# Two expert layers: ScalarE and VectorE written out for all turns, with columns read in place from the tables

**Trace summary.** The page is one execution under the profiler, slowest core; times in us unless marked ns, Lnnn a source line. Parts: engine busy times, 40 slices in busy tenths (PEclk is TensorE's granted clock), DMA queues, the critical chain, the costliest instruction groups (busy, mean ns, idle before and its releaser), DMA issues. The chain is left out here.

```text
span 1621.7 us, 38380 instructions
## 1 busy us (share of the span) xinstructions
PE 1397.3 (86%) x11898; PEld 939.7 (58%) x11898; DVE 1223.5 (75%) x2825; ACT 1160.4 (72%) x2631; POOL 863.3 (53%) x1140
## 2 busy tenths in 40 slices
PE   5999869999999999978991599999977707999998
PEld 2445434445445445434440499999933307999997
DVE  5777588888888888837866677777778585777776
ACT  5788527777777777767873488888746606888886
POOL 4688635445445445443435477777423106777772
PEclk9999859999999999999995699999979858999999
DMA  5022211111111111000116133222201131323332
GB/s 161 30 75 85 74 35 45 41 44 44 40 45 43 40 44 44 19 2 20 34 39 204 46 58 68 54 52 53 51 14 40 53 104 40 85 66 69 75 81 52
DMA packets 127646, 91.92 MB, mean 57 GB/s; under 512 B 18800, under 2 KB 121008, under 8 KB 127536
## 3 DMA queue, kind: packets, MB, share of 16 engines
q1 hardware_dynamic: 110128, 69.47, 15.0%
q0 software_dynamic: 17408, 20.99, 6.7%
HBM read 55.26 MB, written 35.13 MB: 56 GB/s over the span
## 5 line engine op out<-in xcount | busy, mean ns | idle before, releaser
L837 DVE TENSOR_REDUCE negmax<-s 128x2 f32<-128x1024 f32 (+3 forms) x384 | 389.3, 1044 | 55.3 <-PE s L822 47.6
L1051 ACT ACTIVATE at_p<-at_x_ps 128x512 f32<-128x512 f32 x640 | 355.3, 596 | 100.6 <-PE at_x_ps L935 96.1
L1374 POOL DMA_INDIRECT e_x_in<-xn,e_rows x256 | 269.3, 1052 | 171.7 <-issue 87.2
L1106 POOL TENSOR_SCALAR_AFFINE_SELECT at_p<-at_p 128x256 f32<-128x256 f32 (+1 forms) x448 | 190.4, 439 | 246.0 <-ACT at_p L1051 245.8
L1528 DVE TENSOR_TENSOR e_hid_lo<-e_hid,e_hid_hi 128x512 fp32r<-128x512 f32 x256 | 175.6, 691 | 86.0 <-ACT e_hid_hi L1481 84.8
L935 PE MATMUL at_x_ps<-qr,kr 50*128 50x512 bf16 (+3 forms) x1024 | 221.2, 304 | 20.3 <-ACT at_p L1051 11.3
L816 PE MATMUL s<-kr,qr 48*128 48x512 bf16 (+3 forms) x1024 | 176.8, 311 | 11.8 <-DVE negmax L837 7.2
L1480 ACT ACTIVATE e_hid<-e_h_ps 128x512 f32<-128x512 f32 x256 | 157.4, 615 | 32.0 <-PE e_h_ps L1420 31.8
L951 PE MATMUL at_o_ps<-at_p,at_va 128*32 128x512 f32 (+3 forms) x2048 | 178.1, 443 | 0.0
L1481 ACT ACTIVATE e_hid_hi<-e_h_ps 128x512 fp32r<-128x512 f32 x256 | 158.5, 619 | 0.0
L935 PEld LDWEIGHTS at_x_ps<-qr,kr 50*128 50x128 bf16 x1024 | 66.5, 94 | 157.0 <-ACT at_p L1051 143.4
(11 more groups left out here) (217 smaller groups left out, 3325.0 us busy)
## 6 DMA issues: line engine op xcount, KB each, us to landing
sums<-xres SPq DMA_DIRECT2D x32, 256.0 KB
xres<-sums SPq DMA_DIRECT2D x32, 256.0 KB, 2.9
qr<-q_parts SPq DMA_DIRECT2D x128, 48.0 KB
kr<-k_parts SPq DMA_DIRECT2D x128, 48.0 KB
xres<-in_x_dram SPq DMA_DIRECT2D x8, 512.0 KB, 8.3
qr<-q_parts SPq DMA_DIRECT2D x128, 32.0 KB
xn<-m_n_xhat SPq DMA_DIRECT2D x16, 256.0 KB, 2.3
e_x_in<-xn,e_rows POOLq DMA_INDIRECT x256, 2.7
```

The lines of the kernel that those rows point to most:

```text
L837: self.nc.vector.tensor_reduce(out, scored, AX.X, ALU.max, negate=True).then_inc(self.s_read, 1)
L1051: a.activation(p_sb[g % 2][:, i, :], x_ps[i % 2][:], ACT.Exp, scale=SCALE).then_inc(x_read, 1)
L1106: sel = gp.affine_select(out=part, in_=part, compare_op=ALU.is_ge, fill=0.0, base=0, pattern=[[0, n] for n in part.shape[1:-1]] + [[1, P]] ...
L1374: nc.gpsimd.indirect_dma_start(out=x_in[k][u][:], out_offset=None, in_=xn_dram, in_offset=bass.IndirectOffsetOnAxis(ap=rows[:, at:at + 1], ...
```

**Timings so far.**

- median of 3 runs: 1619.36 us
- profiled execution, its span: 1621.7 us
- PE busy: 1397.3 us, 86% of the span
- DVE busy: 1223.5 us, 75%
- ACT busy: 1160.4 us, 72%
- POOL busy: 863.3 us, 53%
- instructions: 38380
- DMA: 91.92 MB, mean 57 GB/s

**Task.**

```python
def _L1_ffn_ref(x, gate_w, w1, w2):
    NUM_EXPERTS = 8
    EXPERT_CAPACITY = 2.0
    n, t, d = x.shape
    e = gate_w.shape[0]
    k = int(EXPERT_CAPACITY * t / e)
    scores = jnp.einsum('ntd,ed->nte', x, gate_w)
    probs = jax.nn.softmax(scores, axis=-1)
    g, m = jax.lax.top_k(probs.transpose(0, 2, 1), k)
    batch_idx = jnp.arange(n)[:, None, None]
    xin = x[batch_idx, m]
    h = jnp.einsum('nekd,edf->nekf', xin, w1)
    h = jax.nn.gelu(h, approximate=False)
    h = jnp.einsum('nekf,efd->nekd', h, w2)
    out_tok = g[..., None] * h
    out = jnp.zeros((n, t, d), dtype=x.dtype).at[batch_idx, m].add(out_tok)
    return out
...
x = x + 0.5 * _L1_ffn_ref(_layernorm(x, axis=-1), ...)
x = x + _L1_attn_ref(_layernorm(x, axis=-1), ...)
x = x + 0.5 * _L1_ffn_ref(_layernorm(x, axis=-1), ...)
```

**Change tried.** ScalarE and VectorE run all 8 turns written out (`slots`); TensorE keeps its loop (now `looped`). As the turn is then a number known when the program is built, both read the column of weights or places directly from the table as the operand of one value per partition. The copies of columns, their tiles, their semaphore `cols_done` and the waits for it go.

```diff
--- before.py
+++ after.py
@@ -1300,7 +1300,7 @@
 
         local, rows, weight = choose_tokens(nc, lambda n, sh, d: tmp.enter_context(nc.sbuf_tensor(n, sh, d)), sem, h, probs, name,
                                             keep_rows, weights)
-        loc_c, wgt_c = two("loc_c", [K, U], F32), two("wgt_c", [K, U], F32)
+        column = lambda table, i, k, u: table[:, (i * U + u) * E + k:(i * U + u) * E + k + 1]
         x_in = [[t(f"x_in{k}{u}", [K, D], F32) for u in range(U)] for k in range(S)]
         x_hi, x_lo = two("x_hi", [D, N]), two("x_lo", [D, N])
         hid = two("hid", [P, HC, N], F32)
@@ -1316,7 +1316,7 @@
         gathered = [[s(f"gathered{k}{u}") for u in range(U)] for k in range(S)]
         scattered = {k: [s(f"scattered{k}{u}") for u in range(U)] for k in BY_DMA}
         reloaded = [s(f"reloaded{u}") for u in range(U)]
-        cols_done, hot_done = s("cols_done"), s("hot_done")
+        hot_done = s("hot_done")
         t_full, xh_done, xl_done, h_full, gelu_done, hl_done = (
             s("t_full"), s("xh_done"), s("xl_done"), s("h_full"), s("gelu_done"), s("hl_done"))
         yt_full, yt_read, y_full, yh_done, yl_done, returned = (
@@ -1324,7 +1324,17 @@
         acc_read, o_full, x_added, stored = s("acc_read"), s("o_full"), s("x_added"), s("stored")
         whole = lambda a: a.bitcast(F32)
 
-        def slots(eng, slot, between=None):
+        def slots(slot, between=None):
+
+            for i in range(TU):
+                for k in range(S):
+                    slot(i, k)
+            for k in range(S - 1):
+                slot(TU, k)
+                if between is not None:
+                    between(k)
+
+        def looped(eng, slot):
 
             for k in range(S):
                 slot(0, k)
@@ -1333,8 +1343,6 @@
                     slot(r + 1, k)
             for k in range(S - 1):
                 slot(TU, k)
-                if between is not None:
-                    between(k)
 
         def step_at(i, k, stage):
 
@@ -1462,7 +1470,7 @@
                             after(pe, x_added, turn * U + u)
                             transpose_chunks(pe, o_ps, acc_sb[u], h["ident"]).then_inc(o_full, 1)
 
-                slots(pe, slot)
+                looped(pe, slot)
 
             @block.scalar
             def _(act):
@@ -1483,35 +1491,24 @@
                 def copy_y(i, k, q):
                     act.wait_ge(yt_full, q + 1)
                     a.activation(y_t[k % 2][:], yt_ps[:], ACT.Copy).then_inc(yt_read, 1)
-
-                def columns(i, k, q):
-
-                    after(act, yl_done, q - 1)
-                    hots = len([x for x in BY_PE if x <= k - 2]) if k >= 2 else len([x for x in BY_PE if x <= k - 2 + S]) - len(BY_PE)
-                    after(act, hot_done, i * len(BY_PE) + hots)
-                    for src, dst in ((local, loc_c), (weight, wgt_c)):
-                        of_turn = src[:, bass.ds(i * U * E, U * E)].rearrange("p (u e) -> p e u", u=U)
-                        a.activation(dst[k % 2][:], of_turn[:, k], ACT.Copy).then_inc(cols_done, 1)
 
                 def weigh(i, k, q):
                     if k in BY_DMA:
                         return
                     act.wait_ge(y_full, q + 1)
-
-                    act.wait_ge(cols_done, q * 2 + 2)
                     for u in range(U):
-                        y = a.activation(y_hi[k % 2][:, u, :], y_ps[:, u, :], ACT.Copy, scale=wgt_c[k % 2][:, u:u + 1])
+                        y = a.activation(y_hi[k % 2][:, u, :], y_ps[:, u, :], ACT.Copy, scale=column(weight, i, k, u))
                     y.then_inc(yh_done, 1)
 
                 def slot(i, k):
-                    run(i, k, (3, columns), (0, split_x), (1, gelu), (2, copy_y), (3, weigh))
+                    run(i, k, (0, split_x), (1, gelu), (2, copy_y), (3, weigh))
                     turn = turn_at(i, k, SUMS_AT)
                     if turn is not None:
                         act.wait_ge(returned, turn * len(BY_PE) + len(BY_PE))
                         for u in range(U):
                             a.activation(acc_sb[u][:], acc[u][:], ACT.Copy).then_inc(acc_read, 1)
 
-                slots(act, slot)
+                slots(slot)
 
             @block.vector
             def _(dve):
@@ -1531,25 +1528,23 @@
                 def weigh(i, k, q):
                     if k in BY_DMA:
                         dve.wait_ge(y_full, q + 1)
-                        dve.wait_ge(cols_done, q * 2 + 2)
                         for u in range(U):
 
                             after(dve, scattered[k][u], i * 16)
-                            y = v.tensor_scalar(y_row[k][:, u, :], y_ps[:, u, :], wgt_c[k % 2][:, u:u + 1], None, ALU.mult)
+                            y = v.tensor_scalar(y_row[k][:, u, :], y_ps[:, u, :], column(weight, i, k, u), None, ALU.mult)
                         y.then_inc(yl_done, 1)
                         return
                     dve.wait_ge(yh_done, i * len(BY_PE) + BY_PE.index(k) + 1)
                     for u in range(U):
-                        y = v.scalar_tensor_tensor(out=y_lo[k % 2][:, u, :], in0=y_ps[:, u, :], scalar=wgt_c[k % 2][:, u:u + 1],
+                        y = v.scalar_tensor_tensor(out=y_lo[k % 2][:, u, :], in0=y_ps[:, u, :], scalar=column(weight, i, k, u),
                                                    in1=whole(y_hi[k % 2][:, u, :]), op0=ALU.mult, op1=ALU.subtract)
                     y.then_inc(yl_done, 1)
 
                 def one_hot(i, k, q):
                     if k in BY_DMA:
                         return
-                    dve.wait_ge(cols_done, q * 2 + 1)
                     for u in range(U):
-                        one = v.tensor_scalar(hot[k % 2][:, u, :], h["iota"][:], loc_c[k % 2][:, u:u + 1], None, ALU.is_equal)
+                        one = v.tensor_scalar(hot[k % 2][:, u, :], h["iota"][:], column(local, i, k, u), None, ALU.is_equal)
                     one.then_inc(hot_done, 1)
 
                 def slot(i, k):
@@ -1568,7 +1563,7 @@
                     elif k == 3:
                         next_norm.apply_dve(dve, 0, None)
 
-                slots(dve, slot, first_norm if next_norm is not None else None)
+                slots(slot, first_norm if next_norm is not None else None)
 
             @block.sync
             def _(sp):
```

**Predicted.** The prediction took TensorE to bound the expert layers. It summed 0 in the steady part, 0 in the drain and 0.1 to 0.4 us gained per fill, about 0.4 us in all, to 1619.0 us, range 1616.5 to 1622.5.

**After the run.** About level: a run takes 0.32% more time than it did.

The changed kernel takes 1624.5 us (median of 5 runs, 1623.18 to 1628.5) beside 1618.93 us (1618.55 to 1619.83) for the kernel before: ratio 1.0032, 95% interval 1.0018 to 1.0046. It is slower, by 0.32%, and outside the predicted range. The profiled execution of after has a span of 1622.7 us; that of before had 1621.7 us.

The account below looks back on a forecast made before the run.

Parts of the forecast that it names:

- TensorE sets the pace: Steady stretches of both expert layers: TensorE busy all the time at full granted clock, ScalarE 27.9 and VectorE 24.8 of 33 us.
- The copies lie off the path where TensorE is saturated: Steady part: removing ScalarE's 128 column copies per layer, 0.46 us of each roughly 4.1 us slot, only adds waiting for TensorE.
- Late code is the danger: ScalarE and VectorE stopping on code first run late would starve TensorE, near 1631 us; slower by over 0.2% got 11%.
- TensorE keeps its loop and all its matmuls: Expert layers: TensorE's own work was taken as unchanged by the edit; the steady part was put at 0.
- the steady part: Stretches of the expert layers between fill and drain, where TensorE is always busy; forecast change 0.
- The other terms of the sum: Drain, where a layer empties: 0; fill, where a layer starts: 0.1 to 0.4 us gained each.
- each fill: Start of each expert layer: two copies, 0.46 us, before a split of x go; 0.1 to 0.4 us gained.

**Why the prediction was wrong.**

**The outcome and its main cause.** The kernel became slower by 5.6 us, from 1618.93 to 1624.5 us, where no change was forecast (1619.0 us, range 1616.5 to 1622.5, 11% for slower by over 0.2%). The main cause is where the tiles stand in SBUF. Removing the four small tiles of column copies moved all later tiles of the two expert layers down by 128 bytes per partition, and with that TensorE's matmuls with the two matrices start about 120 ns apart instead of 117 to 119. A turn of 8 slots takes 32.92 us instead of 32.71, and the stretch from the first to the last expert's output 253.10 us instead of 251.57, in both layers: 3.05 us together. These 3.05 of the 5.6 us are traced to single matmuls; that the whole loss comes and goes with the places is shown by the times. It is shown from both sides. The changed kernel with four unused tiles in the place of the removed ones took 1619.37 us, with 251.57 and 251.56 us in the two layers. The kernel before with nothing changed but the place of its four small tiles, and so of those behind them, took 1624.47 us, with 253.10 us in each.

**"TensorE sets the pace" was right.** It was busy in all of the steady windows at the full granted clock, 2.4 GHz, before and after. This is also why so small an effect on each matmul reached the end undiminished: there was no slack to take it up.

**"The copies lie off the path where TensorE is saturated" was right.** ScalarE's instructions in a window of 33 us fell from 80 to 64, its busy time from 27.88 to 26.37 us, and with the places of the tiles kept this brought nothing: 1619.37 us against 1619.47.

**"Late code is the danger" was the wrong rival.** The strongest way to slower was named as ScalarE and VectorE stopping on code that is first run late, at near 1631 us. With both engines written out, and the copies and the places of all tiles kept as before, the kernel took 1619.71 us, 32.71 us per turn. The Trainium skill, "Runtime: NRT & Kernel Launch", section "Instruction fetch mechanics", says that the cost of passing from one block of instructions to the next is mostly hidden. The run agrees: nothing of it reaches TensorE here.

**The step that failed** is the sentence "TensorE keeps its loop and all its matmuls", from which the sum took 0 for the steady part. The matmuls were the same in number, order, shape and data, and their durations as the page shows them were nearly so (for the low part of x with the first matrix 282 ns in the mean before and 285 after). But the place of their operands was part of the change, and with it their rate. The diff shows this in one removed line, of tiles ahead of all the others; that it moves them was not weighed. In place of 0 the steady part cost 1.5 us in each layer. The other terms of the sum hardly mattered. Of the 0.1 to 0.4 us hoped for in each fill under 0.1 us came: with the tiles in the same places, the way from the first transposition to the first expert's output took 13.56 us without the copies and 13.65 us with them in the second layer, 13.39 and 13.45 us in the first.

**What stays open.** Of the 5.6 us the layers' marks show 3.05. The rest lies outside the marks: ahead of the first layer's and between the two layers', where TensorE's clock is granted at half (1.2 GHz) for a few microseconds more in one execution than in another. From 60 to 80 us, in a layer that the change does not touch, the granted clock was 0.92 after and 0.91 with the places moved, 1.00 with the places put back and with only the code written out, but also 0.91 in the profiled execution of the kernel before. Yet the other 2 us are hardly an accident of a few executions: of 50 with the tiles in their old places the shortest took 1617.76 us, of 15 with the tiles moved the shortest took 1622.73. Why the two slow kernels lie 5 us up and not 3 is not settled by this. Nor is it shown which operand's place counts (the streamed tiles by themselves, their distance from the weights, or tiles that other engines write meanwhile), or whether the effect returns at other distances: only 0 and 128 bytes were tried. A gap of 256 bytes, weights moved together with the tiles, and hidden rows moved alone were not tried.

On contention the Trainium skill, "SBUF — State Buffer", section "Who interferes with whom", has it that TensorE and ScalarE never wait for another engine's accesses. The traces neither bear this out nor contradict it, since they do not tell who or what delays the matmuls; they show that the rate of a TensorE that waits for nobody in the profile still depends on the places of the tiles, by 1.2% for the second matrix's matmuls as the steps of about 118.6 and 120.0 ns have it.

**What to carry to other kernels.**

Where TensorE is saturated, any change that adds or removes a tile ahead of its operands is also a change to those operands' addresses: when an edit moves the time by some tenths of a per cent and no wait has changed, put unused tiles in the place of the removed ones and time that before looking for a cause in the edit. Compare the distance between the same two matmuls in two traces. Busy shares hide a change of rate, and counts in equal windows can mislead: one window of 48 us held 378 matmuls at the faster rate and 379 at the slower. A saving on an engine with 15% of slack under a TensorE with none brought nothing here (1619.37 us against 1619.47 with the tiles in place), and so a side effect of 1 to 2 ns per matmul decided the sign.

**What the runs showed of the hardware that was not expected.**

- Matmuls of 128 x 256 in fp32r with the full granted clock start 117 to 119 ns apart (118.6 in the mean with the second matrix) with the streamed tiles at one set of places and about 120 ns apart with all of them 128 bytes per partition lower, in all turns and both layers, with the same step in five traces (32.71 or 32.92 us per turn, none in between). Both places have the same remainder modulo 128 bytes.
- Loops or written-out code on ScalarE and VectorE made no difference to TensorE: 251.56 us against 251.57 us for 63 slots.
- ScalarE's copies of 128 x 2 numbers took 0.23 us each, 29.3 us in a layer, and taking them away without moving another tile changed the time by a ratio of 1.0004 (0.9989 to 1.002).
